# Row choice by halves, constants after the first layernorm, and split waits at the last head: a gather-fed layer stack on one core

## The edit

It has four parts. GpSimd waits for row numbers (`rows_ready`), no longer for the weights, and for each half of eight separately: at a quad's first place and at place 8 of its first head. VectorE computes the first half's row numbers before it looks for the second eight. In `begin` the first layernorm comes ahead of the operations that spread constants, and ScalarE and TensorE wait for constants later. For the last head TensorE multiplies the side rows before it waits for the last group of gathered rows, and the output projection of the last tile is split into six heads, ahead of `attend`, and two behind it.

```diff
 def gathers(t):
...
                     if h % QUAD == 0:
-                        pool.wait_ge(choice_ready, t.n * 2 + h // QUAD + 1)
+
+                        pool.wait_ge(rows_ready, t.n * 4 + 2 * (h // QUAD) + 1)
...
                         for j in range(j0, j1):
+                            if h % QUAD == 0 and j == TOPK // 2:
+
+                                pool.wait_ge(rows_ready, t.n * 4 + 2 * (h // QUAD) + 2)
+                                pool.sem_inc(pool_go, 1)
                             pool.indirect_dma_start(
...
+            def top_places(half):
+                ks = slice(half * 8, half * 8 + 8)
+                then(V.tensor_scalar(top_place[:, :, ks], top_u[:, :, ks], PLACE, None, ALU.mult))
...
 def pairs_first(t, d):
...
                 settle()
+                top_places(0)
...
 def pairs_rest(t, d):
...
-                then(V.tensor_scalar(top_place[:, :, :], top_u[:, :, :], PLACE, None, ALU.mult))
+                top_places(1)
...
 def pair_rows(t, d, half):
...
-                mark(V.tensor_reduce(row_f[:, :, ks], apart[:, :, :, 0:n], AX.X, ALU.min, apply_absolute_value=True))
+                then(V.tensor_reduce(row_f[:, :, ks], apart[:, :, :, 0:n], AX.X, ALU.min, apply_absolute_value=True))
+                hs = slice(QUAD * d, QUAD * (d + 1))
+                V.tensor_tensor(row_idx[:, t.p, hs, ks], row_f[:, :, ks],
+                                head_row[:, hs].unsqueeze(2).to_broadcast([P, QUAD, 8]),
+                                ALU.add).then_inc(rows_ready, 1)
 
             def pair_weights(t, d):
                 hs = slice(QUAD * d, QUAD * (d + 1))
-                settle()
-                mark(V.tensor_tensor(row_idx[:, t.p, hs, :], row_f[:, :, :],
-                                     head_row[:, hs].unsqueeze(2).to_broadcast([P, QUAD, TOPK]), ALU.add))
...
 step of VectorE, and the same in begin
                             if turn == T_PAIRS[d] + 2:
+                                pair_rows(nxt, d, 0)
                                 pairs_rest(nxt, d)
-                                pair_rows(nxt, d, 0)
...
+            def constants():
+                dve.wait_ge(consts_made, POOL_CONSTS)
+                dve.wait_ge(gat_consts_loaded, 16 * len(GAT_CONSTS))
+                V.tensor_copy(a_left[:, :], a_cols[:, 0:1].to_broadcast([P, P])).then_inc(consts_spread, 1)
...
             def begin(t):
                 f_norm0(t)
+                constants()
                 f_edges(t)
...
 weigh of TensorE
-                pe.wait_ge(rows_landed[h][group], (t.n + 1) * (16 * (j1 - j0)))
                 acc = ps_kv[b][:, 0:2, :].rearrange("p a b -> p (a b)")
                 if j1 == TOPK and h == SIDE_HEAD:
...
                     ins.then_inc(side_done, 1)
+                pe.wait_ge(rows_landed[h][group], (t.n + 1) * (16 * (j1 - j0)))
                 for j in range(j0, j1):
...
-            def t_wo(t, behind):
+            def t_wo_first(t, behind):
+                pe.wait_ge(at_oT_done, t.n * 4 + 3)
+
+                pe.wait_ge(side_ready, t.n + 1 + behind)
+                for h in range(H - 2):
+                    mm(ps_hid[:, 0, :], at_oT_sb[:, h, :], wo_sb[:, h, :], start=h == 0, stop=False)
+
+            def t_wo_last(t):
                 pe.wait_ge(at_oT_done, t.n * 4 + 4)
-
-                pe.wait_ge(side_ready, t.n + 1 + behind)
-                for h in range(H):
-                    ins = mm(ps_hid[:, 0, :], at_oT_sb[:, h, :], wo_sb[:, h, :], start=h == 0, stop=h == H - 1)
+                for h in range(H - 2, H):
+                    ins = mm(ps_hid[:, 0, :], at_oT_sb[:, h, :], wo_sb[:, h, :], start=False, stop=h == H - 1)
                 ins.then_inc(mem_out, 1)
...
             def end(t):
...
                 turn_p(t, H // 2 - 1)
+                t_wo_first(t, 0)
                 attend(t, H // 2 - 1)
-                t_wo(t, 0)
+                t_wo_last(t)
```

More of the change, by code:

```diff
@@ L275, in build @@
         top_exp = sem("top_exp")
+        rows_ready = sem("rows_ready")
         choice_ready = sem("choice_ready")
@@ L724, in step @@
                 own.restart()
+            def constants():
+                dve.wait_ge(consts_made, POOL_CONSTS)
+                dve.wait_ge(gat_consts_loaded, 16 * len(GAT_CONSTS))
+                V.tensor_copy(a_left[:, :], a_cols[:, 0:1].to_broadcast([P, P])).then_inc(consts_spread, 1)
+                V.tensor_copy(a_right[:, :], a_cols[:, 1:2].to_broadcast([P, P])).then_inc(consts_spread, 1)
+                V.tensor_scalar(place[:, :], place_i[:, :], PLACE, None, ALU.mult).then_inc(consts_spread, 1)
+                V.tensor_scalar(head_row[:, :], head_i[:, :], float(NKEY * NKEY), None, ALU.mult).then_inc(consts_spread, 1)
+                for g in range(2):
+                    r = slice(g * G, (g + 1) * G)
+                    V.tensor_copy(ident_g[r, :], ident[r, r]).then_inc(consts_spread, 1)
+                    V.tensor_copy(before_g[r, :], before[r, r]).then_inc(consts_spread, 1)
+                V.memset(causal[G:P, 0:G], NEG_CAUSAL).then_inc(consts_spread, 1)
             def begin(t):
                 f_norm0(t)
+                constants()
                 f_edges(t)
@@ L740, in begin @@
                     pairs_first(t, d)
+                    pair_rows(t, d, 0)
                     pairs_rest(t, d)
-                    pair_rows(t, d, 0)
                     pair_rows(t, d, 1)
@@ L756, in end @@
                 t_out(t)
[L758 to L768, removed]
             first, last = Tile(0, 0), Tile(TILES // 2 - 1, 1)
@@ L945, in begin @@
                 rstd(t, 0)
+                act.wait_ge(consts_made, POOL_CONSTS)
                 copy_xnT(t, 0)
@@ L978, in _ @@
             A.preload_act_table_set("natural_log_exp_and_others")
-            act.wait_ge(consts_made, POOL_CONSTS)
             first, last = Tile(0, 0), Tile(TILES // 2 - 1, 1)
@@ L1158, in step @@
                     if prev:
-                        if turn == T_WO: t_wo(prev, 1)
+                        if turn == T_WO:
+                            t_wo_first(prev, 1)
+                            t_wo_last(prev)
                         if turn == T_NORM2: turn_xn(prev, 2)
@@ L1175, in begin @@
                 f_project(t)
+                pe.wait_ge(consts_spread, 2)
                 f_edges(t)
@@ L1207, in _ @@
             pe.wait_ge(gat_consts_loaded, 16 * len(GAT_CONSTS))
-            pe.wait_ge(consts_spread, 2)
             first, last = Tile(0, 0), Tile(TILES // 2 - 1, 1)
```

## What the kernel has to compute

```python
x = x + _L0_gnn_ref(_layernorm(x, axis=-1), adj, L0_gnn_W, L0_gnn_a)
x = x + _L0_ffn_ref(_layernorm(x, axis=-1), ...)   # below
x = x + _L1_gnn_ref(_layernorm(x, axis=-1), adj, ...)
x = x + _L1_ffn_ref(_layernorm(x, axis=-1), ...)

# _L0_ffn_ref, 8 heads, 128 keys on each of two sides
scores, idx = jax.lax.top_k(sim, 16)
score = scores[0][..., :, None] + scores[1][..., None, :]   # 16 x 16 candidates
final_scores, pk_idx = jax.lax.top_k(score, 16)
kv_scores = softmax(final_scores)
k = einsum('bnhk,bnhkd->bnhd', kv_scores, keys_table[ind])
v = einsum('bnhk,bnhkd->bnhd', kv_scores, values_table[ind])
out = causal_attention(q, k, v) @ Wo
```

## The kernel as it stood

| what | before |
|---|---|
| time, median of 3 (lowest to highest) | 9943.52 us (9943.14 to 9945.47) |
| profiled execution: its own time / span | 9945.41 us / 9943.7 us |
| busy share: GpSimd, TensorE, ScalarE, VectorE | 75%, 65%, 45%, 44% |
| chain that ended last | GpSimd 69%, issue 23%, TensorE 3%, DMA 2%, VectorE 2% |
| issue of the first input tile (64 KB) | at 0.96 us |
| a 64 KB weight load issued beside it, to landing | 2.1 us |
| last VectorE operation of the first choice (L616) ends | 48.92 us |

### Profiler output for the unedited kernel

The page is one execution under the profiler, slowest core; times in us unless marked ns, Lnnn a source line. Parts: engine busy times, 40 slices in busy tenths (PEclk is TensorE's granted clock), DMA queues, the critical chain, the costliest instruction groups (busy, mean ns, idle before and its releaser), DMA issues.

```text
span 9943.7 us, 186119 instructions
## 1 busy us (share of the span) xinstructions
PE 6413.9 (65%) x26240; PEld 5196.7 (52%) x26240; DVE 4372.0 (44%) x21066; ACT 4457.4 (45%) x12801; POOL 7452.7 (75%) x7889
## 2 busy tenths in 40 slices
PE   5666666666666666666666666666666666666665
PEld 4555555555555555555555555555555555555554
DVE  4534445344353453444534435345344453443533
ACT  3444444444444444444444444444444444444443
POOL 6777777777777777777777777777777777777776
PEclk7888888887888888888888888888888888888887
DMA  3444433343333433333333344333333333333333
GB/s 101 111 112 112 111 112 112 111 112 111 112 112 111 112 111 112 112 111 112 112 112 112 111 112 112 111 112 111 112 112 111 112 112 111 112 111 112 112 111 92
DMA packets 493167, 1101.58 MB, mean 111 GB/s; under 512 B 178944, under 2 KB 239488, under 8 KB 491776
## 3 DMA queue, kind: packets, MB, share of 16 engines
q0 software_dynamic: 377856, 1032.30, 36.6%
q1 hardware_dynamic: 79104, 37.66, 1.6%
q10 hardware_dynamic: 34816, 17.90, 0.8%
HBM read 1082.99 MB, written 4.19 MB: 109 GB/s over the span
## 4 chain that ended last, share of the span: by engine, by line
POOL 69%; issue 23%; PE 3%; DMA 2%; DVE 2%; ACTq 1%; ACT 0%; POOLq 0%; DVEq 0%
POOL rows L444 69%; PE ps_kv L994 2%; DMA rows<-in_table_dram,row_idx 2%; ACTq L359 1%; DVE hid_e L680 0%; PE ps_hid L994 0%; ACTq L353 0%; POOLq L440 0%; PE ps_c L994 0%; DVE best_u L538 0%; ACT at_p L831 0%; PE ps_sim L994 0%; DVE best_u L550 0%; PE ps_at L994 0%; DVE row_f L603 0%
## 5 line engine op out<-in xcount | busy, mean ns | idle before, releaser
L444 POOL DMA_INDIRECT rows<-in_table_dram,row_idx x7872 | 7448.7, 946 | 2446.6 <-issue 2429.2
L994 PE MATMUL ps_kv<-rows,diag 128*128 128x256 f32 x15744 | 4929.2, 475 | 2954.0 <-DMA rows<-in_table_dram,row_idx 1889.2
L994 PEld LDWEIGHTS ps_kv<-rows,diag 128*128 128x128 f32 x15744 | 3653.2, 240 | 3889.2 <-DMA rows<-in_table_dram,row_idx 1662.1
L810 ACT ACTIVATE diag<-ident,row_w 128x128 f32<-128x128 f32 x8192 | 3189.0, 400 | 2778.1 <-issue 2761.1
L467 DVE SCALAR_TENSOR_TENSOR ln_c<-ln_r,ln_ve 128x1 f32<-128x1 f32 x256 | 56.6, 221 | 1415.5 <-ACT ln_r L786 1414.4
L476 DVE TENSOR_TENSOR at_sm<-ps_at,causal 128x256 f32<-128x256 f32 x256 | 108.7, 424 | 1151.8 <-PE ps_at L994 1149.6
L831 ACT ACTIVATE at_p<-at_sm,at_negmax 128x128 f32<-128x128 f32 x512 | 201.2, 394 | 413.3 <-DVE at_negmax L478 313.3
L498 DVE SCALAR_TENSOR_TENSOR edge<-edge_raw 128x64 f32<-128x64 f32 x64 | 14.6, 229 | 810.9 <-ACT edge_raw L854 810.9
L600 DVE TENSOR_TENSOR apart<-ps_pair,top_place 128x640 f32<-128x640 f32 (+1 forms) x256 | 355.2, 1388 | 13.8
L529 DVE MAX8 best<-ps_sim 128x8 f32<-128x128 f32 x1024 | 226.8, 284 | 303.8 <-PE ps_sim L994 300.2
L603 DVE TENSOR_REDUCE row_f<-apart 128x32 f32<-128x640 f32 (+1 forms) x256 | 355.0, 1387 | 8.8
(11 more groups left out here) (155 smaller groups left out, 6854.4 us busy)
## 6 DMA issues: line engine op xcount, KB each, us to landing
side<-in_table_dram SPq DMA_DIRECT2D x23552, 1.0 KB
side<-in_table_dram ACTq DMA_DIRECT2D x17408, 1.0 KB
rows<-in_table_dram,row_idx POOLq DMA_INDIRECT x7872
x_in<-in_x_dram SPq DMA_DIRECT2D x64, 64.0 KB
out_dram<-out_sb SPq DMA_DIRECT2D x64, 64.0 KB
adj_in<-in_adj_dram SPq DMA_DIRECT2D x64, 32.0 KB
wq_pk_sb<-in_wq_pk_dram SPq DMA_DIRECT2D x1, 512.0 KB, 4.4
keys_sb<-in_keysT_dram SPq DMA_DIRECT2D x2, 256.0 KB, 5.6
```

The costliest lines, as they stand in the source:

```text
L444: pool.indirect_dma_start(out=rows[:, slot, j, :], out_offset=None, in_=table, in_offset=bass.IndirectOffsetOnAxis(ap=row_idx[:, t.p, h, j ...
L810: ins = A.activation(diag[:, h % 2, j, :], ident[:, :], ACT.Copy, scale=row_w[:, t.p, h, j:j + 1])
L994: return T.matmul(out, lhsT, rhs, start=start, stop=stop)
```

## On the chip

The edit hardly moved the run time (-0.13%).

The kernel now takes 9930.05 us, median of 22 runs (9928.65 to 9934.66), against 9943.27 us for the kernel before in as many (9942.07 to 9945.47). The ratio is 0.9987 with a 95% interval of 0.9981 to 0.9992: 13.2 us less, 0.13%. The forecast was 9932.7 us, from 9928 to 9938.

The account below looks back on a forecast made before the run. GpSimd's gathers were taken to bound the kernel: start, unbroken train and tail. Gains of 2.7 + 6.1 + 1.6 + 0.4 = 10.8 us led to a forecast of 9932.7 us, from 9928 to 9938.

Parts of the forecast that it names:

- GpSimd's train of 7872 gathers: On GpSimd: an unbroken train of gathers 1.25 us apart bounds the kernel; the change touches only the start and tail.
- Row numbers by halves: Start, from the search for the second eight to the first gather: 9.36 us become 3.3 us, a gain of 6.1 us.
- Layernorm ahead of the constants: Start: layernorm statistics could begin near 3.2 us, not at 6.00 behind the constants; a gain of 2.7 us.
- Side products in TensorE's wait: Tail: side products fill the 1.57 us that TensorE idles ahead of them; a gain of 1.6 us.
- Projection split: Tail: six of eight heads fill only the 0.46 us wait for ScalarE and delay `attend` by the rest; gain 0.4 us.
- The train: GpSimd, between first and last gather: the change hardly touches this stretch, so no term of the sum counts it.
- The waits are free: GpSimd's 128 added waits and increments cost nothing; the rival, 0.30 us each, 38 us lost, 9971 us, was given little (slower: 0.04).

## Looking back

### Why the forecast held, and where its terms were off

The forecast was that GpSimd's train of 7872 gathers, 1.25 us apart, sets the time, so that only the stretch ahead of the first gather and the one behind the last can change it. That step held, and it is the main cause of the outcome: the first gather starts 9.0 us earlier by the change (49.98 us before, 40.94 us in a kernel that differs from the changed one only in more waits behind the first gathers, in executions in which the first similarity products, queries against keys, ran equally slowly), and with it everything behind; the tail was 3.0 us shorter in the two profiled executions. When GpSimd was made to wait for both halves of the row numbers, the first gather moved back by 5.83 us and the kernel was only 6.8 us faster than before, not 13.2 (two groups of runs, 8.5 and 5.2 us faster). The forecast's 10.8 us fell short of the 13.2 because no term was counted too high, three were counted too low, and the train was left out.

- *Row numbers by halves, forecast 6.1 us.* Right: with the choice by halves alone the first gather came 7.06 us earlier, of which one is the faster products of that execution. The gain is the search for the second eight and its two passes over 1728 numbers, some 1.96 us each, which now run beside the first gathers, and 0.6 us for the weights, which GpSimd no longer waits for.
- *Layernorm ahead of the constants, forecast 2.7 us.* It gave 2.9 us, at the products that follow. The forecast's own rows give as much: an input issued at 0.96 us that takes 2.1 us lands at 3.06, and 6.00 less 3.06 is 2.9; it had rounded this to 3.2 and counted 2.7. The statistics began at 2.82 us, as the input landed sooner still. Alone the part brought 3.0 us.
- *Side products in TensorE's wait, forecast 1.6 us.* Mis-sized: alone the kernel was 2.2 us faster, and from the last gather to the product with its rows it took 3.3 us instead of 5.5 (3.5 with the whole change). I had counted only the 1.57 us of idle time. The group of products ahead of them ended late in the trace of before (1.67 us behind the start of the last gather), and where it ends sooner (1.14 us, with the side products moved alone), the side products vanish wholly. In one execution, in which that group began 1.0 us later and took 3.23 us and not 1.99, they did not: there it took 6.2 us.
- *Projection split, forecast 0.4 us.* Mis-sized: at the same pace of TensorE it is 0.8 us. From the last transpose of the attention weights to the end of the projection it took 5.93 us unsplit and 5.10 us split, both with a granted clock of 0.50 (1.2 GHz) up to the end. Of that, 0.46 us are a wait for ScalarE, but the one ahead of the attention product; the equal wait on the projection's own line, which the forecast quoted, is still there. The rest is that groups without a wait between them overlap, by some 0.2 us each. The forecast also kept TensorE's pace of before, and this is not fixed: the stretch took 5.41 us before, with the clock rising within the projection, 4.29 us in the profiled execution of the whole change, where it had risen to 1.00 (2.4 GHz) for the last two heads, and 5.11 us in a kernel with the same tail (GpSimd waiting for both halves), where it had not. So a part of the tail's 3.0 us belongs to the executions and not to the change. The Trainium skill, "TensorE: Matmul & The Clock Gate", "Part 1: The HAM clock gate", gives the clock gate just these two levels; the trace agrees, with 0.50 and 1.00 in all stretches that hold no switch.
- *The train, forecast as untouched.* This step was off by a little. The waits are free, as forecast: with 384 more of them the kernel was 13.7 us faster than before, against 13.2 without. But with VectorE's new order 44 to 59 gathers of a trace were slow (more than 1.275 us to the next one) where there were 84 to 106, which is 1.7 to 3.7 us in the traces. In the times it is smaller: the choice by halves alone brought 7.3 us, 1.2 more than its 6.1 us at the start, and faster first products in some of those runs may be in that, too.

The parts alone add up to 14.0 us (choice by halves 7.3, layernorm 3.0, side products 2.2, projection 1.5), the whole change gave 13.2; runs of one kernel spread over 2 us and more, so the 0.8 us between them stay open.

Why fewer gathers are slow is not shown. Of the 106 slow ones before, 23 ran beside the product that turns positions into places and 23 beside a scaling of the hidden layer, both single-input operations of VectorE; of the 44 after, 6 and 1. All eight traces divide so: 16 to 25 and 12 to 23 in the four with VectorE's old order, 3 to 6 and 1 to 4 in the four with the new one. The scaling is not changed, and it ran beside about as many gathers in all (115 before, 109 after), so what moved is when it meets a gather. The Trainium skill, "SBUF — State Buffer", "SBUF: two separate sides", says that some operations of VectorE lock a port that GpSimd needs for writing descriptors; that fits, but no run here isolates it.

### What to carry to other kernels

Where one engine runs an unbroken train, the time is its start, the train and the tail, and each microsecond ahead of its first instruction counts once: look for what the first instruction really needs (here eight row numbers for each head, not sixteen with their weights) and give it that first. Tail work that needs no late data belongs ahead of the wait, and its gain depends on what the engine did just before, and on TensorE's clock in that execution: compare stretches with the same granted clock. A gain paid once is small beside a train of 7872 gathers; check it on the markers of the trace, since times that spread over 2 us hide it.

### What the runs showed of the hardware

- The first similarity products took 634 or 379 ns (median of 16) in executions whose TensorE work up to there was the same, and moved the first gather by 1.0 us. What differs is when the granted clock rose. The clock records in the trace of before begin with a rise to 1.00 at 27.86 us: the eight products ahead of it (from 24.04 us) took 634 ns (the first 794), the four behind it (from 29.46 us) 379 ns (the first 483). In the trace after, the rise came at 20.51 us, just as the query products ended, and all twelve took 379 ns (the first of each group 483). Later the clock fell to 0.50 (at 31.28 and 27.34 us), and the last four took 634 ns (the first 796) in both. All eight traces agree; in that of the kernel with both halves first no rise is recorded before 73.6 us, and all sixteen products were slow. Ahead of its first record a trace's granted clock reads 1.00 (as from 24 to 26 us before), which is no measurement: there the durations tell the level. The Trainium skill, "TensorE: Matmul & The Clock Gate", "Part 1: The HAM clock gate", says that the switch falls differently from run to run and that its records can't always be trusted; these rows agree with the first, and the records that are there agree with the durations.
- The gathers took 946 ns on average in some executions and 947 ns in others, and the profiled trains lie either at 9846 to 9849 us or at 9856 to 9859 us. It is not the kernel's doing: with the choice by halves alone the profiled execution took 9935.70 us and the other nine runs, in the same session and on the same chip, 9946.37 to 9948.87 us. That 10 us is nearly as large as the change, so only runs of one session were compared.
